# Copying the unshifted half of the channels with ScalarE instead of by DMA, ahead of the feed-forward's norm

### Which function is being tuned?

```python
def shift_tokens(t):                 # the upper 64 channels come from the token before
    a, s = jnp.split(t, 2, -1)
    s = jnp.pad(s, ((0, 0), (1, 0), (0, 0)))[:, :-1]
    return jnp.concatenate([a, s], -1)

for i in range(DEPTH):               # DEPTH = 6
    x = attn_layer(shift_tokens(x), Wqkv[i], q_scale[i], k_scale[i], Wo[i]) + x
    x = ffn_layer(shift_tokens(x), ln_g[i], ln_b[i], W1[i], b1[i], W2[i], b2[i]) + x

def ffn_layer(x, g, bln, W1, b1, W2, b2):
    mu = x.mean(-1, keepdims=True)
    var = ((x - mu) ** 2).mean(-1, keepdims=True)
    xn = (x - mu) / jnp.sqrt(var + 1e-05) * g + bln
    hg = xn @ W1 + b1
    a, gate = jnp.split(hg, 2, -1)
    return a * jax.nn.gelu(gate, approximate=False) @ W2 + b2
```

### What does the change do?

One transfer of each group, 128 partitions x 4 tiles x 64 channels, is taken out of the queue. ScalarE copies the same data at the start of the same step, ahead of its exponentials, once the four tiles of `X` are complete and the buffer is free. VectorE's statistics wait for two transfers and for that copy instead of for three transfers.

```diff
             def ff_stats(G):
                 half = G % halves
-                w.wait_ge(xf_in[half], 48 * (G // halves + 1))
+                w.wait_ge(xf_in[half], 32 * (G // halves + 1))
+                w.wait_ge(S["xf_left"], G + 1)
                 w.wait_ge(S["row_in"], 16 * rows_passed(G - 1))
...
+            def ff_left(G):
+                l, b, half = of_group(G)
+                w.wait_ge(S["x_attn"], GROUP * (G + 1))
+                w.wait_ge(S["xf_norm"], max(0, GROUP * (G - halves + 1)))
+                e.copy(Xs[half][:, :, 0:HEAD_DIM], X[:, b * tiles + half * GROUP:b * tiles + (half + 1) * GROUP, 0:HEAD_DIM]
+                       ).then_inc(S["xf_left"], 1)
+
...
                 ff_here = s >= FF and G < n_groups
+                if ff_here and k == 0:
+                    ff_left(G)
                 if ff_here and k == 3:
                     ff_norm(G)
                 if 0 <= s - 4 < n_tiles:
...
                 w.wait_ge(S["xf_norm"], max(0, GROUP * (G - halves + 1)))
-                e.dma_start(to[:, :, 0:HEAD_DIM], xg[:, :, 0:HEAD_DIM]).then_inc(xf_in[half], 16)
                 e.dma_start(to[1:P, :, hi], xg[0:P - 1, :, hi]).then_inc(xf_in[half], 16)
                 e.dma_start(to[0:1, 1:GROUP, hi], xg[P - 1:P, 0:GROUP - 1, hi]).then_inc(xf_in[half], 16)
```

More of the change, by code:

```diff
@@ L102 @@
 sc mx sub v_proj v_ready vw_first ex sm recip p_norm pT pt pv ot wo x_attn
-f_stat f_mv f_var f_rstd xf_norm f_nT xft h gel u_one u f_out x_ff final""".split()
+xf_left f_stat f_mv f_var f_rstd xf_norm f_nT xft h gel u_one u f_out x_ff final""".split()
 def build(nc, ins, out, scratch, parts_dram, rows_dram):
```

### Where does the old version spend its time?

How to read it: one execution, slowest core, us unless ns; L and a number is a source line. 1 busy time by engine, 2 the same in 40 slices (tenths; PEclk the granted TensorE clock), 3 DMA queues, 4 the chain that set the end, 5 groups by cost and what they waited for, 6 DMA issues and landing times.

```text
span 2052.4 us, 74670 instructions
## 1 busy us (share of the span) xinstructions
PE 1874.7 (91%) x32776; PEld 1251.1 (61%) x32776; DVE 1657.7 (81%) x1819; ACT 1373.8 (67%) x2014; POOL 1391.8 (68%) x1277
## 2 busy tenths in 40 slices
PE   3999997889999999999899999999999999999985
PEld 1434443466666666666666666767666667677663
DVE  5777770889798888989888888799888888998852
ACT  1366565766777777777667776777677767777753
POOL 1011112999787889788877787878788878887810
PEclk7699999899999999999999999999999999999998
DMA  3041100232233323333233323233333333222221
GB/s 106 31 148 47 49 22 23 55 88 68 69 86 77 91 68 86 89 78 87 65 84 71 98 65 91 65 88 86 78 86 73 83 90 76 68 69 66 70 66 47
DMA packets 144036, 151.52 MB, mean 74 GB/s; under 512 B 60760, under 2 KB 85596, under 8 KB 142944
## 3 DMA queue, kind: packets, MB, share of 16 engines
q1 hardware_dynamic: 143712, 146.75, 28.5%
HBM read 35.75 MB, written 5.44 MB: 20 GB/s over the span
## 4 chain that ended last, share of the span: by engine, by line
PE 39%; DVE 22%; SPq 15%; issue 10%; ACT 9%; DMA 3%; POOL 1%; DVEq 0%; ACTq 0%; POOLq 0%
SPq L1314 12%; PE banks L485 6%; PE banks L579 4%; DVE arena L643 3%; PE banks L422 3%; PE banks L512 3%; PE banks L525 3%; DVE ss L732 3%; DVE arena L781 3%; DVE mx_t L767 3%; PE banks L494 3%; PE banks L552 3%; PE banks L589 3%; PE banks L562 2%; DVE arena L740 2%
## 5 line engine op out<-in xcount | busy, mean ns | idle before, releaser
L1150 POOL TENSOR_TENSOR arena<-arena,tab_sl 128x512 f32<-128x512 f32 x384 | 589.9, 1567 | 15.8 <-ACT arena L951 8.3
L1158 POOL TENSOR_TENSOR arena<-arena 128x1024 f32<-128x1024 f32 x192 | 491.9, 2582 | 0.0
L485 PE MATMUL banks<-w_qkv,arena 128*128 128x512 f32 x768 | 370.0, 627 | 30.9 <-ACT arena L932 24.7
L740 DVE TENSOR_TENSOR arena<-arena,rn 128x1024 f32<-128x1024 f32 x192 | 374.6, 1991 | 5.4 <-POOL rn L1129 5.0
L982 ACT ACTIVATE arena<-arena 128x1024 f32<-128x1024 f32 x96 | 101.5, 1058 | 354.6 <-DVE arena L771 354.6
L485 PEld LDWEIGHTS banks<-w_qkv,arena 128*128 128x128 f32 x768 | 144.0, 197 | 189.4 <-issue 180.1
L781 DVE TENSOR_TENSOR arena<-banks,tab_cl 128x1024 f32<-128x1024 f32 x192 | 226.6, 1219 | 26.1 <-ACT arena L951 24.3
L643 DVE TENSOR_REDUCE arena<-banks 128x1 f32<-128x512 f32 (+3 forms) x352 | 183.4, 587 | 66.3 <-PE banks L382 57.2
L889 ACT ACTIVATE arena<-banks 128x512 f32<-128x512 f32 (+2 forms) x352 | 156.4, 529 | 100.3 <-PE banks L404 89.8
L1100 POOL TENSOR_SCALAR_AFFINE_SELECT arena<-arena 128x512 f32<-128x512 f32 x64 | 40.9, 640 | 267.5 <-ACT arena L889 267.3
L732 DVE TENSOR_REDUCE ss<-arena 128x32 f32<-128x2048 f32 x96 | 218.5, 2276 | 1.3 <-ACT arena L957 1.3
(11 more groups left out here) (111 smaller groups left out, 3021.2 us busy)
## 6 DMA issues: line engine op xcount, KB each, us to landing
arena<-arena SPq DMA_DIRECT2D x1512, 64.0 KB, 2.0
arena<-parts_dram SPq DMA_DIRECT2D x64, 144.0 KB
w_qkv<-Wqkv SPq DMA_DIRECT2D x6, 1024.0 KB, 5.5
parts_dram<-arena SPq DMA_DIRECT2D x12, 256.0 KB, 3.0
tab_cl<-tab_c SPq DMA_DIRECT2D x6, 512.0 KB, 7.2
tab_sl<-tab_s SPq DMA_DIRECT2D x6, 512.0 KB
w_o<-Wo SPq DMA_DIRECT2D x6, 512.0 KB
w_qkv<-Wqkv SPq DMA_DIRECT2D x6, 512.0 KB, 4.3
```

The lines of the kernel that those rows point to most:

```text
L485: last = e.matmul(ps[:, BANK * c:BANK * (c + 1)], xsT[b][:, P * t:P * (t + 1)], w_qkv[:, at:at + BANK], start=True, stop=True)
L740: e.tensor_tensor(to, to, rn[n % 4][:, HEADS * m:HEADS * (m + 1)].unsqueeze(2).to_broadcast([P, HEADS, HEAD_DIM]), ALU.mult).then_inc(S["r ...
L1150: e.tensor_tensor(qk_sw[:, m, :].rearrange("p (h d) -> p h d", d=HEAD_DIM)[:, :, d:d + HALF], raw[:, m, :].rearrange("p (h d) -> p h d", d ...
L1158: e.tensor_tensor(to, to, qk_sw[:, m, :], ALU.add).then_inc(S["rs"], 1)
```

### How fast was the old version?

| what | value |
|---|---|
| time before, median of 3 | 2050.93 us (2050.44 to 2051.26) |
| the profiled execution: its own time, its span | 2054.17 us, 2052.4 us |
| TensorE, VectorE, ScalarE, GpSimd busy | 91%, 81%, 67%, 68% |
| chain that ended last, by engine | PE 39%, DVE 22%, SPq 15%, issue 10%, ACT 9% |
| largest line of that chain | SPq L1314, 12% |
| L1324 on SPq, the unshifted half: min/median/max | 0.677/0.681/1.182 us, 24 times |
| L1325 on SPq, the shifted half | 0.762/0.780/0.818 us, 24 times |
| L1326 on SPq, three rows of 256 bytes | 6.882/7.024/8.055 us, 24 times |
| L1329 on SPq, one row | 0.551/0.560/0.571 us, 12 times |
| groups whose L1324 to L1326 stand in the chain | 6 of 24 |

### What did the forecast say?

It took TensorE and, behind each group's shift, the sync engine's queue to bound the kernel in turns. Six groups saving 4 to 9 us, partly taken back by other waits, with a free copy, gave 2045 us, range 2032 to 2051.

### Faster or slower?

Run time stayed within half a per cent, down by 0.41%.

| what | before | after |
|---|---|---|
| median, six runs each | 2050.98 us | 2042.23 us |
| ratio to before, 95% interval | | 0.9959 (0.9943 to 0.9976) |
| the profiled execution, its span | 2054.17, 2052.4 us | 2040.20, 2038.4 us |
| TensorE, VectorE, ScalarE, GpSimd busy | 91, 81, 67, 68% | 92, 81, 68, 68% |
| chain, by engine | PE 39, DVE 22, SPq 15, ACT 9% | PE 36, DVE 24, SPq 14, ACT 10% |

The kernel is faster by 8.75 us in the medians; by the ratio, which is worked out from the single executions and can differ from the quotient of two medians by about 0.001, it is 0.41% (0.24 to 0.57%). Three slow executions among all that follow, of 2618.52, 2876.2 and 6999.5 us, are left out of the ratios, though not of the medians. The two profiled executions differ by 14 us.

A forecast was written before the change was run, and what follows sets the result against it.

The forecast's parts named there:

- The queue bounds the kernel behind each group's shift: Behind each group's shift, late window transfers on the sync engine's queue delay ScalarE's write of the values, which waits 33.4 us.
- A hold of about 7 us stays: At the three single rows, the queue's 7.04 us probably remains, as the 127-partition transfer ahead seems to use one engine.
- The removed transfer put packets ahead on that engine: On the 127-partition transfer's engine, the removed transfer's packets went ahead; without them the hold ends 0.7 to 1.5 us earlier.
- Six of 24 groups carry it to the end: Six of 24 groups have these issues in the chain; at 0.7 to 1.5 us each, 4 to 9 us.
- ScalarE's copy is free: ScalarE's added copy, under 1.06 us, falls where it idles for VectorE's subtraction, 3.8 us each, so should cost nothing.
- 2056 us by a late exponential: ScalarE's copy behind Gelu work finds no idle time, delaying exponentials 24 x 0.4 us, half given back; no separate chance.
- 2005 us by a hold that vanishes: The queue's 7 us go with the removed transfer, saving 6 x 8 us, ending near 2005 us; no separate chance.

### Why was the prediction right, and which of its terms were off?

The main cause of the measured 8.75 us is the time for which one issue held the sync engine's queue: 0.68 us and a gap of 0.04 us in each of 24 groups. With a transfer of the same size put back beside ScalarE's copy the kernel took 0.9994 of the time before. With one of 16 rows put back, which held the queue 0.57 us and moved 1/32 of the data, it took 0.9992. With four such, 2.5 us for each group with their gaps and 1/8 of the data, it took 1.0081. The changed kernel took 0.9959, and 0.9963 when it was measured again. So what was saved is queue time, not moved data.

- **The queue bounds the kernel behind each group's shift, that is, behind the transfers of the shifted rows.** Right: the kernel's time follows the queue's, as the four ratios show. The waits in single profiles go the same way, but they scatter. ScalarE's write of the values waited 33.4 us for transfers before, 21.2 and 13.6 us in two profiles of the changed kernel, 31.9 us with the transfer put back, 22.0 us with the one of 16 rows, and 47.4 us with four of them.
- **A hold of about 7 us stays: the queue stands at three single rows because the transfer ahead of them, of 127 partitions, goes through one DMA engine.** Its median was 7.024 us and is 7.018 us. With the 127 partitions cut into 112 and 15 it was 0.754 us, so it belongs to the transfer ahead. For the one engine speak the 0.08 of 16 engines and 17 to 18 GB/s during the hold.
- **The removed transfer put packets ahead on that engine, so the hold ends 0.7 to 1.5 us earlier.** The upper part was wrong. The hold kept its length to within 0.01 us, so it ends earlier only by the issue and the gap that are gone, 0.72 us.
- **Six of 24 groups carry it to the end, 4 to 9 us.** This count was the weak term. With the 0.72 us that were really saved, six groups give 4.3 us, half of the measured 8.75, which are 12 times 0.72 us. The count of groups whose shift stands in the chain isn't a constant either: it is 6 before, 4 and 2 in two profiles of the changed kernel, 7 with four small transfers and 0 with the 127 partitions cut in two. That the measured time came out so near the forecast of 2045 us is in part luck, as a saving for each group that was put too high made up for a count that was too low. The traces show two things that the count leaves out. The queue also loads the next layer's projection weights, and TensorE waited 4.8 us for them at the query and key projection before and 0.5 us after. And a wait of TensorE for some microseconds can cost more than its length: after 3.39 us of idleness eight matmuls took 5.37 instead of 3.70 us, at a mean granted clock of 0.68. How the gain divides among these was not measured by itself.
- **ScalarE's copy is free.** Right. It takes 0.404 us, and in 23 of 24 groups ScalarE then still waits 1.49 us or more for VectorE. With the copy left out the kernel took 0.9978 (0.9961 to 0.9996), no faster than with it.
- **The two other ways, 2056 us by a late exponential and 2005 us by a hold that vanishes.** Neither came. The second was also priced too high. With the hold really gone, by the cut in two, the kernel took 0.9961 (0.9948 to 0.9975), median 2038.2 us: the 5 us for each group bought hardly more than the 0.7 us had. In that trace, from 372 to 2012 us, TensorE no longer waits at the query and key projection for anything that hangs on the queue, the queue's share of the chain is 4% (before 15%), and TensorE and VectorE have 40% and 31%. Whether the cut is worth a few microseconds beyond the change stays open, as the intervals overlap and the two did not run side by side.

### What carries over to other kernels?

A queue that issues many transfers in program order is an engine like the others: count its holds for each stage, and the issues behind the one in question, before the bytes. The worth of its time isn't constant: here 1.8 us more than before in each group cost 0.8%, 0.7 us less gained 0.4%, and over 5 us less beyond that gained nothing measurable, since TensorE and VectorE then made up most of the chain. A small copy moved to an engine is free where that engine next waits for something that comes later anyway, and the wait right behind each copy shows it. The sum of such waits over one profile shows it badly: in two profiles of the same kernel it was 352.5 and 360.2 us, and ScalarE's wait for transfers 21.2 and 13.6 us.

### What did the runs show of the hardware that was not expected?

The price of these issues hardly depended on what they moved: 16 rows of 256 bytes held the queue 0.57 us and 512 pieces of 256 bytes 0.68 us. A transfer of 127 partitions is issued in 0.78 us and holds up not itself but the tiny one behind it, which shows 7.0 us in the profile. And the cut pair of 112 and 15 partitions with the three rows took 2.4 us of queue (0.672 + 0.940 + 0.754), against 7.8 us (0.770 + 7.018) for the uncut transfer and the rows.
